# Causal mask of the natural scores: from a product on TensorE to an addition in VectorE's maximum

**Trace summary.** One profiled execution on the slowest core, in us unless ns is written; L12 is line 12 of the kernel. 1 busy time (PEld: TensorE's weight loads), 2 busy tenths in 40 slices (PEclk: granted clock), 3 DMA queues, 4 the chain that ended last, 5 costly groups with the idle time before them and its releaser, 6 DMA issues.

```text
span 1503.1 us, 25826 instructions
## 1 busy us (share of the span) xinstructions
PE 1443.8 (96%) x10024; PEld 672.2 (45%) x10024; DVE 724.6 (48%) x1246; ACT 565.8 (38%) x1081; POOL 289.2 (19%) x284
## 2 busy tenths in 40 slices
PE   4899999999999997999999999999999999979998
PEld 2455444544454443444444444444444444334443
DVE  7666354554455421126666666666666666101101
ACT  4444123322332310000566666666666666610000
POOL 4222022222222200000011111111111111135543
PEclk9999999999999998999999999999999999999999
DMA  6443132232223247121122222222222221125453
GB/s 230 162 162 134 63 84 63 63 84 59 67 63 82 65 106 205 63 85 56 51 62 74 73 73 74 73 74 74 73 73 72 71 71 40 33 72 186 147 168 112
DMA packets 145401, 136.94 MB, mean 91 GB/s; under 512 B 83744, under 2 KB 112416, under 8 KB 145120
## 3 DMA queue, kind: packets, MB, share of 16 engines
q1 hardware_dynamic: 48285, 90.80, 18.9%
q10 hardware_dynamic: 97027, 44.89, 11.4%
HBM read 93.06 MB, written 42.47 MB: 90 GB/s over the span
## 4 chain that ended last, share of the span: by engine, by line
PE 82%; issue 9%; POOL 3%; DMA 3%; DVE 1%; SPq 1%; ACT 1%; POOLq 0%; ACTq 0%; DVEq 0%
PE ps L962 41%; PE ps L1121 10%; PE ps L1098 9%; PE ps L1037 8%; PE ps L1125 8%; PE ps L1040 2%; PE ps L1015 2%; PE ps L1101 2%; POOL small L521 1%; SPq L343 1%; DMA v_scr<-arena 1%; POOL small L517 1%; DMA arena<-in_k_fill 1%; POOL arena L533 0%; DMA arena<-arena 0%
## 5 line engine op out<-in xcount | busy, mean ns | idle before, releaser
L962 PE MATMUL ps<-arena 128*128 128x512 f16 x3584 | 796.6, 382 | 27.7 <-DVE arena L840 9.1
L962 PEld LDWEIGHTS ps<-arena 128*128 128x128 f16 (+1 forms) x3584 | 350.1, 99 | 445.0 <-issue 13.6
L869 DVE TENSOR_REDUCE arena<-ps 128x1 f16<-128x512 f32 (+3 forms) x768 | 377.3, 551 | 209.2 <-PE ps L1040 129.7
L697 ACT ACTIVATE arena<-ps 128x512 f32<-128x512 f32 (+3 forms) x768 | 334.3, 497 | 248.2 <-PE ps L1101 166.2
L1098 PE MATMUL ps<-arena 128*128 128x512 f16 (+3 forms) x768 | 238.1, 328 | 3.2 <-ACT arena L697 1.6
L1037 PE MATMUL ps<-arena 127*128 127x512 f16 (+3 forms) x768 | 234.7, 327 | 0.0
L840 DVE TENSOR_SCALAR arena<-ps 128x1024 f32<-128x1024 f32 x48 | 58.8, 1225 | 252.8 <-PE ps L962 226.2
L1121 PE MATMUL ps<-arena 128*32 128x512 f32 (+3 forms) x1536 | 163.3, 497 | 0.4 <-issue 0.2
L1125 PE MATMUL ps<-arena 128*32 128x512 f32 (+3 forms) x1536 | 159.1, 486 | 0.0
L1098 PEld LDWEIGHTS ps<-arena 128*128 128x128 f16 x768 | 74.4, 97 | 147.3 <-issue 61.7
L558 POOL TENSOR_TENSOR arena<-arena 128x512 f32<-128x512 f32 x32 | 40.8, 1274 | 496.8 <-DMA arena<-r_scr 496.8
(11 more groups left out here) (48 smaller groups left out, 739.7 us busy)
## 6 DMA issues: line engine op xcount, KB each, us to landing
arena<-in_x SPq DMA_DIRECT2D x32, 512.0 KB, 4.4
arena<-in_wqkv_t SPq DMA_DIRECT2D x48, 256.0 KB, 4.0
base_scr<-arena SPq DMA_DIRECT2D x16, 512.0 KB, 2.8
q_scr<-arena ACTq DMA_DIRECT2D x16, 512.0 KB, 4.1
k_scr<-arena ACTq DMA_DIRECT2D x16, 512.0 KB, 4.5
v_scr<-arena SPq DMA_DIRECT2D x16, 512.0 KB, 2.8
arena<-r_scr SPq DMA_DIRECT2D x128, 64.0 KB, 2.2
arena<-base_scr SPq DMA_DIRECT2D x16, 512.0 KB, 4.0
```

The lines of the kernel that those rows point to most:

```text
L697: nc.scalar.activation(p32[k % PSLOTS][:, j, 0:w], ps[:, TRB[x % RB], 0:w], ACT.Exp, scale=SCALE).then_inc(exp_done, 1)
L869: ins = nc.vector.tensor_reduce(negm[s % 2][:, at:at + 1], ps[:, NATB[use(s, pos) % RB], col:col + width], AX, ALU.max, negate=True)
L962: ins = nc.tensor.matmul(dst[c], lhs(k, a), wparts[:, k, b, c * HALF:(c + 1) * HALF], start=(k == 0 and (a, b) == order[0]), stop=(k == KT ...
```

**Starting point.**

| what | us |
|---|---|
| median of three runs (range) | 1504.92 (1504.29 to 1506.71) |
| the profiled execution's own time | 1504.95 |
| its span in the trace | 1503.1 |
| attention, 800 to 1240 us of the span: length | 440.0 |
| in it, PE busy | 440.0 |
| in it, DVE busy | 281.4 |
| in it, ACT busy | 274.0 |
| granted TensorE clock in it | 1.00 |

**Task.**

```python
xn = _layernorm(x)
qkv = clip(einsum('bsd,ed->bse', xn, Wqkv), -8, 8)
q, k, v = split(qkv); q = _layer_norm(q, ...); k = _layer_norm(k, ...)
scores = einsum('bqhd,bkhd->bhqk', q, k) * scale
scores = scores + slopes[None, :, None, None] * rel[None, None]
scores = where(causal, scores, -1e30)
probs = softmax(scores); out = einsum('bhqk,bkhd->bqhd', probs, v)
x = x + einsum('bsd,ed->bse', out, Wout) + (xn @ binarize(W).T + bias)
```

**Modification.** The mask product of the natural scores is gone. Where a part crosses the diagonal, VectorE now adds a mask to the whole part, negates it, writes it back to the PSUM bank and accumulates the minimum, in one instruction; the other parts keep their reduction. The mask constant grows from 128 to 512 columns (zeros in front), so that its last `width` columns fit a part of any width, and the transfer that loads it at the start grows with it.

```diff
-        mnat = arena[:, at:at + P // 2].bitcast(BF16); at += P // 2
+        mnat = arena[:, at:at + HALF // 2].bitcast(BF16); at += HALF // 2
...
                 for i, key, width, col in parts:
                     at = j * 4 + (i if i < 4 else 16 + i - 4 if key == 0 else 32 + i - 4)
-                    ins = nc.vector.tensor_reduce(negm[s % 2][:, at:at + 1],
-                                                  ps[:, NATB[use(s, pos) % RB], col:col + width],
-                                                  AX, ALU.max, negate=True)
+                    tile = ps[:, NATB[use(s, pos) % RB], col:col + width]
+                    if key + width == P * (i + 1):
+                        ins = nc.vector.tensor_tensor_reduce(tile, tile, mnat[:, HALF - width:HALF], scale=-1.0,
+                                                             scalar=3e38, op0=ALU.add, op1=ALU.min,
+                                                             accum_out=negm[s % 2][:, at:at + 1])
+                    else:
+                        ins = nc.vector.tensor_reduce(negm[s % 2][:, at:at + 1], tile, AX, ALU.max, negate=True)
                 ins.then_inc(nat_out, 1)
...
                 for i, key, width, col in parts:
-                    dst = ps[:, NATB[use(s, pos) % RB], col:col + width]
-                    diagonal = key + width == P * (i + 1)
-                    ins = nc.tensor.matmul(dst, q[0:P - 1, i // 4, j, i % 4 * P:(i % 4 + 1) * P], k[0:P - 1, j, key:key + width],
-                                           start=True, stop=not diagonal)
-                    if diagonal:
-                        ins = nc.tensor.matmul(dst[:, width - P:width], idb, mnat, start=False, stop=True)
+                    ins = nc.tensor.matmul(ps[:, NATB[use(s, pos) % RB], col:col + width],
+                                           q[0:P - 1, i // 4, j, i % 4 * P:(i % 4 + 1) * P], k[0:P - 1, j, key:key + width],
+                                           start=True, stop=True)
                 ins.then_inc(nat_done, 1)
```

More of the change, by code:

```diff
@@ L1192, in bf @@
         return (v.astype(np.float32).view(np.uint32) >> 16).astype(np.uint16)
-    return {"ident_h": eye.astype(np.float16), "ident_b": bf(eye), "mask_nat": bf(nat),
+    return {"ident_h": eye.astype(np.float16), "ident_b": bf(eye), "mask_nat": bf(np.concatenate([np.zeros((P, HALF - P)), nat], axis=1)),
             "mask_tr": bf(nat.T.copy()), "q_fill": q_fill, "k_fill": k_fill, "k_extra": k_extra}
```

**Effect.** Change in run time: -1.6%.

The changed kernel took 1481.95 us (median of 4 runs, 1478.85 to 1484.54) where the kernel before took 1505.82 us (4 runs, 1504.29 to 1507.12): ratio 0.9841, 95% interval 0.9819 to 0.9863, so 23.9 us less. Run again later beside three other kernels it took 1480.88 us against 1506.08 us: ratio 0.9833, interval 0.9819 to 0.9847.

What follows compares the result with a forecast made beforehand. The prediction took TensorE to set the pace in the attention stage. Its terms summed as 1504.9 - 29 + 3, about 1479 us, with a range of 1473 to 1491 us.

Steps and rivals of the forecast that it cites:

- The price of a product: 512 natural-score mask products leave TensorE's full stream at 0.057 us each: some 29 us saved.
- the pipelined 219 ns of the costliest groups: A mask product's pipelined time on TensorE, which the prediction rejected as its price in favour of the chain's 0.06 us.
- VectorE's part: Fused form on VectorE at 690 to 760 ns for 512 columns, most of the extra costing nothing.
- the bound of 36 us: Up to 0.07 us more in each of 512 VectorE instructions: up to 36 us of VectorE time.
- the danger named for the slower side: VectorE's fused instruction taking 1.2 us for 512 columns: over 38 us a group, kernel near 1530 us; slower chance 0.08.
- What comes back: TensorE's waits for VectorE and ScalarE grow as it delivers pieces closer together with three banks: 3 us.
- The start: The larger mask transfer at the start of the kernel costs under 1 us.

Runs made afterwards that it cites:

- no mask at all: Kernel before without the natural scores' mask product and nothing in its place, VectorE keeping plain reductions: 1479.79 us, ratio 0.9831.
- changed with half exponentials: Changed kernel with each exponential from the second group on covering only the first half of its columns: 1476.49 us, ratio 0.9807 to the kernel before.

**Why the prediction was right, and where its terms were off.**

**The cause.** The change saves time because TensorE sets the pace where the natural scores are made, and 512 products leave its stream. With those products alone removed and nothing added on VectorE, the kernel took 1479.79 us against 1506.08 us, a ratio of 0.9831, and the changed kernel beside it 0.9833. With the products kept and VectorE's new instruction alone put in, it took 1505.98 us, ratio 0.9998 (0.9985 to 1.0011). The prediction of 1479 us, range 1473 to 1491, held the measured 1481.95 us, and on these two grounds.

**The price of a product: sized 1 to 3 us too high.** The prediction took the 0.06 us that the chain of waits shows for a mask product, as 0.057 us, and multiplied it by 512: 29 us. The chain's rows are rounded to a hundredth, a sixth of this number, and the prediction gives no row for the third digit. Issued twice, the products added 28.1 us to the stretch from the first to the last natural score product, 54.9 ns each; taken away alone, they freed 26.2 us, 51.2 ns each. So the term was 28 or 26 us, by the way it is measured, and not 29. It was right that the pipelined 219 ns of the costliest groups are no price: by them the change would have saved 112 us.

**VectorE's part: the form right, the cost nearly nothing.** The fused form was expected at 690 to 760 ns for 512 columns; it takes 720 ns, against 683 for the reduction beside it, and its 142 ns read of the accumulator overlaps all but some 0.03 us with the next instruction. VectorE's busy time grew by 22.8 us, under the bound of 36 us. The write back to PSUM, the danger named for the slower side at 1.2 us an instruction, cost no more than that. The 1530 us named for that case don't follow from its own figure: 38 us a group against the 37.83 us measured before would be some 3 us over 15 groups.

**What comes back: 3 us expected; under 1 by one count, 2.5 to 2.8 by the other.** The weight loads of the natural products waited 13.9 us for VectorE in place of 2.9 us, as this view of waits shows for the changed kernel, 660 to 1330 us (total us, times, longest):

```profile
PEld ps L1099 <- ACT arena L697: 51.9, 107, 0.8
...
PEld ps L1039 <- DVE arena L871: 13.9, 50, 0.5
...
PEld ps L1047 <- DVE arena L881: 4.6, 14, 1.2
```

Yet without VectorE's extra work the stretch was only 0.6 to 0.9 us shorter (591.3 against 591.9 and 592.2). And with the mask products kept and only the fused instruction put in, these waits were 8.0 us and the stretch was 617.5 us, no longer than before. So most of these 11 us weren't lost by the stream. With half of the exponentials' columns left out the saving of the change in this stretch was 26.4 us, where it is 25.3 to 25.6 us with all: relieving ScalarE alone, in part, gave back 0.7 to 1.0 us too. Measured from the kernel with only the products removed (26.2 us), what came back is 0.6 to 0.9 us; measured from the 28.1 us that the same products cost when added, it is 2.5 to 2.8 us, near the 3 us of the prediction.

**The start: under 1 us allowed for the larger mask constant, nothing seen.** Its transfer landed 0.3 us later than before's (3.6 us after issue against 3.3). The first trace of the changed kernel began its natural products 2.1 us late, but a second one began 0.3 us early, and a kernel with the small constant 1.5 us late. That goes with VectorE's wait for the stores of V, 26.6 to 29.6 us long in these four traces.

The sum of the prediction was 29 less 3, 26 us. The runs give 25.3 to 25.6 us in the traces' stretch, and 23.9 and 25.2 us by the medians. They can be read as 26.2 less 0.6 to 0.9 or as 28.1 less 2.5 to 2.8. By the first, two terms were too large by about 2 to 3 us each, with opposite signs, and hid each other, which would be luck; by the second, both were nearly right.

**What stays open.** A product added costs 54.9 ns and one removed gives 51.2 ns, 1.9 us over the 512. Neither relieving VectorE nor relieving ScalarE in part closed that gap, but no run relieved both. The chain of waits speaks for the second reading: per group, the transposed score products took 9.27 us in place of 9.12 us once the mask products were gone, and 9.14 us with half of the exponentials' columns left out; the natural ones took 8.11 us in place of 7.98 us, and 7.99 us without the fused instruction. Each share is some 2 us over 15 groups, about the gap, and each kernel with one engine relieved still had the other share; the sizes are rough, as the two together would be some 4 us. That would make the gap hidden waits for the engine that was not relieved. It is not shown: the kernel that would show it, without the fused instruction and with half exponentials, was not run.

**What to carry to other kernels.**

Price an instruction in a full TensorE stream by how far starts lie apart over many of them (here 51 to 55 ns for 128 columns), and not by its listed duration (219 ns) or by one rounded row. Moving such work to an engine with a third of its time free was nearly free here, although each of the 512 instructions that took it over got longer. Waits shown at weight loads are not yet waits of the stream (8.0 us of them cost nothing in one kernel here); the length of a whole group or stretch tells what they cost. And where two engines follow closely behind the one that sets the pace, relieving one at a time can leave the other's waits in place, so relieve both before calling a remainder the first engine's own.

**What the runs showed of the hardware.**

- The fused add, scale and minimum over 512 columns, reading PSUM and a bf16 mask and writing PSUM, takes 720 ns; the plain maximum over the same columns takes 683 ns.
- The accumulator read of 142 ns starts together with the next fused instruction and delays what follows by some 0.03 us: at 512 columns, 0.65 us from start to read in place of 0.62.
- The stretch of TensorE's stream repeats within 0.3 us of 592 between two traces of one kernel, and three kernels without the product (changed, no mask at all, changed with half exponentials) agree within 0.07 us on the length of a group, while the whole times spread over 2 to 7 us. A question of a tenth of a per cent was better answered by the trace than by the medians.
